# A transformer tower's attention stage: value matmuls issued for two steps at once, behind the scores of every even step

## What was changed

Which step's value matmuls are issued where.

At an odd step of a head no value matmuls are issued. At an even step those of the two steps before it are issued, the older first, behind the even step's scores; at step 0 these are the last two steps of the head or slot before. The number of banks, the four exponential buffers, and the step at which each helper operation stands stay as they are. ScalarE's and VectorE's programs stay the same.

```diff
-                        if c >= 1:
-                            values(n, w, h, c - 1)
-                        elif h >= 1:
-                            values(n, w, h - 1, NC - 1)
-                        elif z.prev:
-                            values(z.n - 1, 1 - w, H - 1, NC - 1)
+                        for back in (2, 1) if c % 2 == 0 else ():
+                            if c >= 2:
+                                values(n, w, h, c - back)
+                            elif h >= 1:
+                                values(n, w, h - 1, NC - back)
+                            elif z.prev:
+                                values(z.n - 1, 1 - w, H - 1, NC - back)
...
-            values(z.n - 1, 1, H - 1, NC - 1)
+            for back in (2, 1):
+                values(z.n - 1, 1, H - 1, NC - back)
```

## What the kernel has to compute

```python
scores = jnp.einsum('bshc,bthc->bhst', q, k) * factor
attn = jax.nn.softmax(scores, axis=-1)
ctx = jnp.einsum('bhst,bthc->bshc', attn, v).reshape(b, s, d)
```

## Baseline

| | before |
|---|---|
| median of 3 runs | 2855.58 us |
| profiled execution, its own time | 2853.66 us |
| its span in the profile | 2851.9 us |
| TensorE matmul busy | 2325.0 us (82%) |
| VectorE busy | 1900.2 us (67%) |
| ScalarE busy | 1614.0 us (57%) |
| GpSimd busy | 729.8 us (26%) |
| mean granted TensorE clock | 0.917 |

### Profiler output for the unedited kernel

One profiled execution on the slowest core, in us unless ns is written; L12 is line 12 of the kernel. 1 busy time (PEld: TensorE's weight loads), 2 busy tenths in 40 slices (PEclk: granted clock), 3 DMA queues, 4 the chain that ended last, 5 costly groups with the idle time before them and its releaser, 6 DMA issues.

```text
span 2851.9 us, 59587 instructions
## 1 busy us (share of the span) xinstructions
PE 2325.0 (82%) x17992; PEld 1259.4 (44%) x17992; DVE 1900.2 (67%) x4529; ACT 1614.0 (57%) x3289; POOL 729.8 (26%) x1090
## 2 busy tenths in 40 slices
PE   3878999999899999989999998999944999999000
PEld 2323334344333434433343443333423999999000
DVE  2867888887888888787888878788732444444122
ACT  1357777667677766667776666777721444444000
POOL 1152010342401034240103334010243111111766
PEclk9999999999999999999999999999966999999555
DMA  1363202121120212112021211202002555554442
GB/s 36 66 168 86 36 13 49 32 42 37 31 36 13 49 27 40 32 33 35 14 48 25 40 32 30 35 13 43 14 14 75 156 156 156 157 157 141 100 99 66
DMA packets 142013, 173.47 MB, mean 61 GB/s; under 512 B 27831, under 2 KB 101058, under 8 KB 141744
## 3 DMA queue, kind: packets, MB, share of 16 engines
q1 hardware_dynamic: 122288, 122.76, 19.5%
q0 software_dynamic: 19456, 47.37, 6.2%
HBM read 71.26 MB, written 51.91 MB: 43 GB/s over the span
## 4 chain that ended last, share of the span: by engine, by line
PE 42%; issue 30%; POOL 11%; DVE 11%; ACT 3%; SPq 2%; DMA 1%; DVEq 0%; POOLq 0%; ACTq 0%
PE ps L455 10%; PE ps L684 8%; PE psV L482 7%; DVE mxu L890 4%; POOL slots_in L1330 3%; PE ps L674 3%; PE ps L675 2%; PE ps L676 2%; PE psX L516 2%; POOL G L1397 1%; SPq L338 1%; POOL N L1397 1%; POOL sm L1264 1%; PE psX L666 1%; ACT pr L818 1%
## 5 line engine op out<-in xcount | busy, mean ns | idle before, releaser
L890 DVE TENSOR_REDUCE mxu<-ps 128x1 f32<-128x512 f32 x2048 | 1335.3, 683 | 346.1 <-PE ps L455 334.2
L818 ACT ACTIVATE pr<-ps 128x512 f32<-128x512 f32 x2048 | 1114.7, 594 | 396.1 <-PE ps L472 374.6
L455 PE MATMUL ps<-kst,qst 64*128 64x512 f32 x2048 | 821.4, 477 | 30.8 <-DVE mxu L890 10.2
L472 PE MATMUL ps<-qst,kst 64*128 64x512 f32 x2048 | 823.7, 471 | 25.3 <-ACT pr L818 14.8
L482 PE MATMUL psV<-pr,vt 128*32 128x256 f32 x8192 | 682.5, 406 | 7.2 <-ACT avs L727 4.1
L455 PEld LDWEIGHTS ps<-kst,qst 64*128 64x128 f32 x2048 | 336.7, 194 | 378.4 <-DVE mxu L890 276.0
L472 PEld LDWEIGHTS ps<-qst,kst 64*128 64x128 f32 x2048 | 335.4, 191 | 46.5 <-ACT pr L818 34.0
L482 PEld LDWEIGHTS psV<-pr,vt 128*32 128x32 f32 x8192 | 165.7, 110 | 371.4 <-issue 249.3
L1302 POOL TENSOR_TENSOR Ut<-vcb,pck 128x128 f32<-128x128 f32 x128 | 51.3, 410 | 853.6 <-ACT pck L711 837.5
L684 PE MATMUL ps<-ctxT,pr 128*128 128x128 f32 x2048 | 238.9, 275 | 0.0
L684 PEld LDWEIGHTS ps<-ctxT,pr 128*128 128x128 f32 x2048 | 236.1, 192 | 1.4
(11 more groups left out here) (222 smaller groups left out, 2592.1 us busy)
## 6 DMA issues: line engine op xcount, KB each, us to landing
qst<-qh SPq DMA_DIRECT2D x256, 64.0 KB
kst<-kh SPq DMA_DIRECT2D x256, 64.0 KB
slots_in<-G POOLq DMA_DIRECT2D x64, 256.0 KB, 5.0
N<-slots_in SPq DMA_DIRECT2D x64, 256.0 KB, 4.3
nT<-in_w SPq DMA_DIRECT2D x64, 256.0 KB, 4.4
ctxT<-in_w SPq DMA_DIRECT2D x64, 256.0 KB, 2.7
slots_out<-hb POOLq DMA_DIRECT2D x64, 256.0 KB, 3.8
qst<-ql SPq DMA_DIRECT2D x128, 64.0 KB
```

Source lines behind the costliest of these rows:

```text
L455: pe_.matmul(ps[:, 3 + u % 3, :], qst[half, h // 2, c * P:(c + 1) * P], kst[half, h // 2, 512 * i:512 * i + 512], start=True, stop=True).t ...
L472: pe_.matmul(ps[:, u % 3, :], kst[half, h // 2, c * P:(c + 1) * P], qst[half, h // 2, 512 * i:512 * i + 512], start=True, stop=True).then_ ...
L818: act.activation(pr[:, t % 4, 512 * i:512 * i + 512], ps[:, (2 * t + i) % 3, :], ACT.Exp, scale=SCALE).then_inc(s["exp"], 1)
L890: dve.tensor_reduce(mxu[:, w, h, c, i:i + 1], ps[:, 3 + u % 3, :], AX_X, ALU.max).then_inc(s["p1u"], 1)
```

## Timing with the edit

New time over old: 1.0101, so slower.

The change made the kernel slower: 2887.18 us median (2884.51 to 2892.06, four runs) against 2859.43 us for the kernel before (2850.81 to 2866.26, four runs), ratio 1.0101, 95% interval 1.0066 to 1.0135.

What follows compares the result with a forecast made beforehand. TensorE and VectorE were taken to hold each other in attention, VectorE bounding beyond about 309 us saved. Gross 168 us less 90 us given back, net about 75 us of 2855.6, gave 2780 us, range 2710 to 2880.

Steps and rivals of the forecast that it cites:

- TensorE and VectorE hold each other, so time saved on TensorE can pay, up to 309 us.: Attention stage, 200 to 2050 us: VectorE waits 309.2 us for scores; TensorE savings pay up to that, then VectorE bounds.
- Gross savings of 168 us: 118 us of switches and 50 us of waits for exponentials.: Attention steps: half the score-to-value switches saves 118 us; older step's value matmuls first hides half of 99.3 us ScalarE waits.
- Given back, 90 us, by a wait for a bank in half of the pairs.: Four units on three banks: the fourth waits 0.35 us for the first's maximum, in half the pairs, 90 us.
- Transposes at odd steps overlap the wait for a bank.: Maxima and value transposes in odd steps, no longer behind value matmuls, overlap the bank wait; no size given.
- The way to the other side: Double value block plus preparatory matmuls at even steps starve VectorE and ScalarE: 256 us against 168, about 2945 us; slower 0.22.

Runs made afterwards that it cites:

- light readers: Kernel before with VectorE's maxima and ScalarE's exponentials reading 256 of 512 columns: 2703.44 us with single value sets; the change with the same: 2722.95 us.

## Looking back

### Why the prediction was wrong

It forecast 2780 us, faster by 75 us; the kernel took 2887.18 us, ratio 1.0101 (1.0066 to 1.0135). The time lies beyond the range, on the slower side.

**The main cause.** The change lost time around the helpers, the small matmuls and transposes at fixed steps (the attention work is 16 slots of 64 steps), and in two ways of about the same size. The attention stage took 2131.4 us in the profiled execution against 2090.1, 41.3 us more. One half is TensorE's clock. It stood at 1.2 GHz for 222 us of the attention stage against 171, and the time more lay above all behind the long helpers of steps 38, 39 and 55. Steps 40 to 43, with the same work, took 1.12 us a slot longer with 2.80 us more at 1.2 GHz, and the end of the last slot 7.7 us longer with 19.0 us more. At this price, 0.40 us for each microsecond, the 51 us cost an estimated 20 of the 41.3 us. The other half is a longer order of work. Steps 38 and 39 took 5.99 us in each slot against 4.96, and 5.90 against 4.79 where they ran at the full clock; steps 2 and 3 took 5.08 against 4.48. Steps 14 to 37 gained 1.09 us a slot, which makes up for part of it.

Two experiments bear this out. With single value sets (the value matmuls of one step alone) only around those long helpers, the other 26 of 32 blocks of two sets kept, the kernel took 2857.61 us, ratio 0.9985 (0.9969 to 1.0001): the whole loss sits at six blocks. With two of TensorE's waits there filled by matmuls that add nothing, it took 2864.86 us: 22 us came back, though TensorE had more to do. Steps 40 to 43 fell from 7.96 to 6.41 us, while steps 38 and 39 stayed at 6.09. The time at 1.2 GHz in the attention stage fell to 147 us, below the 171 of the kernel before, so the 22 us are not all of them time that the change had lost.

The Trainium skill, "TensorE: Matmul & The Clock Gate", section "HAM oscillation — how this bites in real kernels", describes a matmul kernel whose clock is halved again and again by waits for data, and puts the price at half of the time spent at the low rate; by this price of the Trainium skill the 51 us more would cost an estimated 26 us. This trace agrees in kind, with 0.40 us for each microsecond instead of 0.50.

**"TensorE and VectorE hold each other, so time saved on TensorE can pay, up to 309 us."** This step failed. The 309 us that VectorE waited for scores were a sum over a stage and said nothing of where. In plain pairs VectorE had little to give: four maxima take about 2.5 us, and steps 12 and 13 took 2.64 us before and 2.66 us after. With maxima and exponentials of half the columns (0.42 us a maximum instead of 0.68), a kernel that leaves out the other half, the same pair went from 2.46 to 2.24 us when its value sets were paired. So the saving is real, 0.22 us a pair, and the full readers hide it. Where helpers stand, the change adds to VectorE's waits, in one slot 0.94 us instead of 0.67 behind the helper of step 38; between 200 and 2050 us they rose from 309.2 to 352.0 us.

**Gross savings of 168 us: 118 us of switches and 50 us of waits for exponentials.** The mechanism was right and the sum close, though each term was off. TensorE's idle time at the switches fell by 148.2 us, its waits for exponentials by 30.9 us, 179 us together. In plain pairs VectorE's pace hid them.

**Given back, 90 us, by a wait for a bank in half of the pairs.** This step failed by its size: as the gross saving was 179 us and the time rose by 28 us, some 207 us were given back. In the plain pair of steps 12 and 13 the whole saving was given back. Where whole steps grew longer, though, the losses were not such waits for a bank: they came with the helpers and the clock, which the sum put at nothing.

**"Transposes at odd steps overlap the wait for a bank."** Not shown: steps 14 to 37 took 1.1 us less a slot, but no run takes this overlap alone. And the opposite effect was missed. Value matmuls issued ahead of a helper fill the time in which the helper waits for another engine. At odd steps nothing fills it now: steps 2 and 3, where one helper waits for another's result, went from 4.48 to 5.08 us, and to 4.51 us with single sets put back there. With the helpers of even steps put ahead of their block as well the kernel took 3069.0 us, ratio 1.0723; how much of that is such filling lost, how much value sums that come later, and how much the clock is not known.

**The way to the other side** was named as VectorE and ScalarE starving in nearly every pair, 2945 us. The side was right, the place was not: six blocks in 32 carry the loss.

What stays open: the shares of the clock and of the order are estimates from one profiled execution each. Why the clock fell is not shown: before the change it fell in 10 of 14 middle slots around the same helpers, and in the slot looked at it did so ahead of any wait at step 39. Nor is it known why it fell behind step 55 of the last slot after the change but not before, where TensorE waited about 2 us at that helper in both (2.05 and 2.12 us). With light readers it fell there with single sets too.

### What to carry to other kernels

Waits summed over a stage don't tell what a saving is worth: take one plain repetition and one with each kind of helper, and ask of each which engine ends it. Matmuls without a deadline are filler for the waits of others: before bunching them, list the waits that they cover. Where TensorE waits near narrow work, look at the granted clock of that stretch, for the matmuls behind it may cost twice.

### What the runs showed of the hardware

The same block of 16 value matmuls took 1.07 us in stretches at a granted clock of 1.00 and 1.93 us at 0.50. Each microsecond at 1.2 GHz made the work around it 0.40 us longer in steps 40 to 43 and at the end of the last slot. Adding matmuls with zero weights, 1.07 us of them into one wait and 1.93 us into another, made the kernel 22 us faster than without them (2864.86 against 2887.18 us). In one slot TensorE had done 16 matmuls of 128x16 before the clock fell at 1326.4 us in the kernel before, and the same 16, the score and maximum units of step 39, a wait of 1.18 us and more such units before it fell at 1349.6 us in the changed one. Two value sets one behind the other held TensorE for 1.00 us, two apart for 2 x 0.57 us.
